# A recommendation tower on one core: four one-hot tables of the first pair are gathered, and the last pair's order is changed

## The diff under test

In the first pair the last four small tables are gathered by GpSimd for both tiles (eight gathers, turns X0 and X1) and transposed, instead of being compared and multiplied; the tables are still loaded and split for the later pairs. Clearing `inter` moves from VectorE to ScalarE, which also copies all blocks of the first two units. The first layer's weights pass through three buffers instead of five places, and w2 is loaded once all seven parts are split. In the last pair three of B's transposes stand ahead of the second unit and ScalarE's copy of B4 ahead of that unit's copies; units 2 and 3 of that pair are halved between ScalarE and VectorE; its layer 1 has a bank for each chunk, and layer 2 waits chunk by chunk.

```diff
+EXTRA = 4
+FIRST = SMALL - EXTRA
+TURN_ORDER_0 = ["A0", "S2", "A1", "S4", "A2", "A3", "A4", "X0", "X1", "B0", "B1", "B2", "B3", "B4"]
...
         def stage_w1(j):
-            at = (hid1, hid1, w2_sb, w2_sb, hid2, hid1, hid1)[j]
-            first = (0, 2, 0, 2, 0, 0, 2)[j]
-            return at[:, first:first + 2, :].rearrange("p c b -> p (c b)")
+            at = (w2_sb[:, 0:2, :], w2_sb[:, 2:4, :], hid2[:, :, :])[j % 3]
+            return at.rearrange("p c b -> p (c b)")
...
@@ SyncE @@
+            for j in range(SLOT):
+                if j >= 3:
+                    sp.wait_ge(w1_split, j - 2)
                 sp.dma_start(stage_w1(j), w1[:, j, :]).then_inc(w1_in[j], 16)
+                if j == 2:
+                    load_ctx(0)
+                    load_ids(3, 1)
...
+            sp.wait_ge(w1_split, SLOT)
+            sp.dma_start(w2_sb[:, :, :], w2).then_inc(weights_in, 16)
...
@@ GpSimd @@
+                if t == 0:
+                    for x in range(2):
+                        for i in range(EXTRA):
+                            k = FIRST + i
+                            gather(extra_rows(x, i), small_tables[k].rearrange("p (c d) -> (p c) d", d=DIM),
+                                   x * EXTRA + i, extra_in[x])
...
@@ TensorE @@
             def layer2(s, g):
-                pe.wait_ge(layer1_out, (g + 1) * H_CHUNKS)
                 for j in range(H_CHUNKS):
+                    if s == 0 and j >= 1:
+                        pe.wait_ge(layer1_out, g * H_CHUNKS + (j + 1))
...
+                else:
+                    transpose(1, 1, g)
+                    layer2(1, g - 1)
+                    transpose(1, 2, g)
+                    transpose(1, 3, g)
+                    multiply(1, g)
+                    transpose(1, 4, g)
...
-            for k in range(0, SMALL, 2):
+            for k in range(0, FIRST, 2):
                 pe.wait_ge(table_split, k + 1)
                 look_up_even(k, 0)
                 pe.wait_ge(table_split, k + 2)
                 look_up_odd(k + 1, 0)
...
+                transpose(0, k // 2, 0)
+            transpose(0, 3, 0)
             transpose(0, 4, 0)
+            transpose_extra(0)
+            multiply(0, 0)
+            transpose_extra(1)
             transpose(1, 0, 0)
-            multiply(0, 0)
+            multiply(1, 0)
             transpose(1, 1, 0)
-            multiply(1, 0)
+            look_up_even(0, 1)
             transpose(1, 2, 0)
-            look_up_even(0, 1)
+            look_up_odd(1, 1)
             transpose(1, 3, 0)
-            look_up_odd(1, 1)
             transpose(1, 4, 0)
+            pe.wait_ge(table_split, SMALL)
             pe.wait_ge(w1_split, SLOT)
             pe.wait_ge(weights_in, 16 * 4)
...
-            for c in range(H_CHUNKS):
-                layer1(c, g)
+            layer1(0, g)
+            layer1(1, g)
+            layer1(2, g, ps_t[0])
+            layer1(3, g, ps_t[1])
+            pe.wait_ge(layer1_out, g * H_CHUNKS + 2)
...
@@ ScalarE @@
+            def last_tile_b(g):
+                copy_tile(1, 0, g)
+                unit(0, g)
+                copy_tile(1, 1, g)
+                copy_tile(1, 2, g)
+                copy_tile(1, 3, g)
+                split_high(0, g)
+                copy_tile(1, 4, g)
+                unit(1, g)
+                split_high(1, g)
...
+            act.wait_ge(zero_made, 1)
+            act.wait_ge(table_split, SMALL)
+            nc.scalar.copy(inter[:, :, :].rearrange("p m b -> p (m b)"), zero[:, :].to_broadcast([P, SLOT * WIDE])
+                           ).then_inc(inter_zero, 1)
+            copy_extra(0)
+            act.wait_ge(sides_in, 16)
+            high_weights(0)
+            high_weights(1)
+            high_weights(2)
             act.wait_ge(inter_zero, 1)
-            act.wait_ge(sides_in, 16)
-            for j in range(SLOT):
+            unit(0, 0, range(QUADS))
+            copy_extra(1)
+            copy_tile(1, 0, 0)
+            split_high(0, 0)
+            unit(1, 0, range(QUADS))
+            copy_tile(1, 1, 0)
+            split_high(1, 0)
+            for j in range(3, SLOT):
                 high_weights(j)
...
+            last_units(g, (2, 3))
...
@@ VectorE @@
             split_table(4)
+            compare(5, 0)
             split_table(5)
-            compare(5, 0)
-            split_table(6)
-            split_table(7)
-            compare(6, 0)
-            split_table(8)
-            compare(7, 0)
-            split_table(9)
-            dve.wait_ge(table_split, SMALL)
-            nc.vector.memset(inter[:, :, :], 0.0).then_inc(inter_zero, 1)
-            compare(8, 0)
-            compare(9, 0)
+            for n in range(FIRST, SMALL):
+                split_table(n)
             compare(0, 1)
             compare(1, 1)
-            for j in range(SLOT):
+            split_weights(0)
+            split_weights(1)
+            split_weights(2)
+            split_low(0, 0)
+            compare(2, 1)
+            split_low(1, 0)
+            for j in range(3, SLOT):
                 split_weights(j)
...
-            unit(2, g)
+            unit(2, g, (0, 1))
             split_low(2, g)
-            unit(3, g)
+            unit(3, g, (0, 1))
```

More of the change, by code:

```diff
@@ L27 @@
 LARGE = FEATURES - SMALL
+EXTRA = 4
+FIRST = SMALL - EXTRA
+IDS_AT = 2 * EXTRA
 TURNS = (LARGE + 3) // 4
@@ L31 @@
 TURN_BANK["S0"] = TURN_BANK["B1"]
+TURN_ORDER_0 = ["A0", "S2", "A1", "S4", "A2", "A3", "A4", "X0", "X1", "B0", "B1", "B2", "B3", "B4"]
+TURN_BANK_0 = dict(zip(TURN_ORDER_0, [TURN_BANK[name] for name in TURN_ORDER]), S0=TURN_BANK["S0"])
 PAIR_TURNS = len(TURN_ORDER)
-A_TURNS = TURN_ORDER.index("A4") + 1
 STAGES = 4
@@ L41, in turn_slots, with turns_of, behind_first, compared @@
     return min(4, LARGE - 4 * k)
+def turns_of(g):
+    first = isinstance(g, int) and g == 0
+    return (TURN_ORDER_0, TURN_BANK_0) if first else (TURN_ORDER, TURN_BANK)
 def turns_until(name, g):
-    return (g + 1) * PAIR_TURNS + TURN_ORDER.index(name) + 1
+    return (g + 1) * PAIR_TURNS + turns_of(g)[0].index(name) + 1
 def turns_before(name, g):
[L49 to L53, removed]
-    return g * PAIR_TURNS + same[-1] + 1
+    order, bank = turns_of(g)
+    at = order.index(name)
+    same = [i for i in range(PAIR_TURNS) if bank[order[i]] == bank[name]]
+    if same[0] < at:
+        return (g + 1) * PAIR_TURNS + max(i for i in same if i < at) + 1
+    return g * PAIR_TURNS + same[-1] + 1
+def behind_first(name, g):
+    order, bank = turns_of(g)
+    return name == [turn for turn in order if bank[turn] == bank["S0"]][0]
+def compared(k, g):
+    return k if isinstance(g, int) and g == 0 else g * SMALL - EXTRA + k
 def tower(nc, ids, ids_small, large_tables, small_tables, ctx_t, w1, w1_sides, b1, w2, b2, w3, out):
@@ L109, in tower @@
         const_zero = sem("const_zero")
+        zero_made = sem("zero_made")
         const_made = sem("const_made")
@@ L114, in tower @@
         looked_up = sem("looked_up")
+        extra_done = sem("extra_done")
+        extra_in = [sem(f"extra_in_{s}") for s in range(2)]
         rows_in = [[sem(f"rows_in_{s}_{k}") for k in range(TURNS)] for s in range(2)]
@@ L159, in load_ids @@
             def load_ids(k, g):
-                n = g * SMALL + k
-                if n >= IDS:
-                    sp.wait_ge(onehot_ready, n - IDS + 1)
+                if (k, g) == (0, 1):
+                    sp.wait_ge(onehot_ready, compared(IDS, 0) + 1)
+                elif g > 0 or k >= IDS:
+                    before = (k - IDS, g) if k >= IDS else (k + (IDS if g > 1 else 0), g - 1)
+                    sp.wait_ge(onehot_ready, compared(*before) + 1)
                 sp.dma_start(ids_wide[:, k % IDS, :],
@@ L173, in load_ctx @@
                 sp.dma_start(inter[CTX_AT:P, SLOT - 1, :], ctx_t[:, g * WIDE:(g + 1) * WIDE]).then_inc(ctx_in, 16)
-            sp.dma_start(ids_sb[:, 0:2 * LARGE], ids[:, 0:2 * LARGE]).then_inc(ids_first, 16)
+            sp.dma_start(ids_sb[:, 0:IDS_AT + 2 * LARGE], ids[:, 0:IDS_AT + 2 * LARGE]).then_inc(ids_first, 16)
             load_ids(0, 0)
+            load_table(0)
             load_ids(1, 0)
-            load_table(0)
             load_table(1)
-            for k in range(2, IDS):
-                load_ids(k, 0)
+            load_ids(2, 0)
             load_table(2)
+            load_ids(3, 0)
             load_table(3)
-            for n in range(STAGES, SMALL):
-                if n + 1 < SMALL:
-                    load_ids(n + 1, 0)
+            load_ids(4, 0)
+            sp.wait_ge(table_split, 1)
+            load_table(4)
+            load_ids(5, 0)
+            sp.dma_start(sides[:, :, :], w1_sides).then_inc(sides_in, 16)
+            for n in range(5, SMALL):
                 sp.wait_ge(table_split, n - STAGES + 1)
                 load_table(n)
-            sp.dma_start(sides[:, :, :], w1_sides).then_inc(sides_in, 16)
-            for j in range(5):
```

(142 more changed lines are left out.)

35 lines of the change are left out of this document (13 added, 22 removed).

## The computation

```python
e = jnp.stack([tbl_0[ids[:, 0]], ..., tbl_26[ids[:, 26]]], axis=1)   # 2048 x 27 x 128
z = einsum('bnd,bmd->bnm', e, e)[:, i, j]                             # i < j: 351 values
h = jnp.concatenate([z, dense_ctx], axis=1)                           # 367 values
h = jnp.maximum(h @ W_top1 + b_top1, 0.0)                             # 512
h = jnp.maximum(h @ W_top2 + b_top2, 0.0)                             # 256
y = h @ W_top3
```

## Baseline

| what | value |
|---|---|
| time, median of 3 runs | 396.69 us (396.57 to 399.46) |
| the profiled execution's own time | 398.65 us |
| its span | 396.7 us |
| TensorE matmul busy | 343.7 us (87%) |
| VectorE busy | 293.0 us (74%) |
| GpSimd busy | 264.0 us (67%) |
| ScalarE busy | 191.0 us (48%) |
| granted TensorE clock, 40 to 80 us, each 10 us | 0.69, 0.97, 0.66, 0.83 |
| granted TensorE clock, 370 to 380 and 380 to 397 us | 0.74, 0.85 |
| one steady pair (83.05 to 341.49 us, six pairs) | 43.07 us |
| the load of w2, from issue to landing (median) | 4.1 us |
| loads of the tables and of most w1 parts (medians) | 8.5 to 9.4 us |

### One profiled run, no edit

One profiled execution on the slowest core, in us unless ns is written; L12 is line 12 of the kernel. 1 busy time (PEld: TensorE's weight loads), 2 busy tenths in 40 slices (PEclk: granted clock), 3 DMA queues, 4 the chain that ended last, 5 costly groups with the idle time before them and its releaser, 6 DMA issues.

```text
span 396.7 us, 14609 instructions
## 1 busy us (share of the span) xinstructions
PE 343.7 (87%) x6288; PEld 323.8 (82%) x6288; DVE 293.0 (74%) x378; ACT 191.0 (48%) x515; POOL 264.0 (67%) x280
## 2 busy tenths in 40 slices
PE   0765676799899999999999999999999999999566
PEld 0764666699789998899889988999889988998465
DVE  4798788677688787977698679878797769773521
ACT  2345157453358327552566425833665156544740
POOL 6787777777777777777777777777777777710000
PEclk9999796899999999999999999999999999999869
DMA  5989149533323432333333332244234333200000
GB/s 177 279 254 323 48 114 157 125 87 85 96 58 77 109 90 69 77 93 85 87 80 77 94 97 57 75 105 91 66 79 96 85 87 80 71 18 2 6 0 2
DMA packets 24233, 37.24 MB, mean 94 GB/s; under 512 B 6672, under 2 KB 17552, under 8 KB 24208
## 3 DMA queue, kind: packets, MB, share of 16 engines
q0 software_dynamic: 8704, 17.84, 19.0%
q1 hardware_dynamic: 15360, 18.92, 17.9%
q10 hardware_dynamic: 144, 0.12, 0.1%
HBM read 36.85 MB, written 0.01 MB: 93 GB/s over the span
## 4 chain that ended last, share of the span: by engine, by line
PE 75%; DVE 10%; ACT 5%; DMA 4%; issue 4%; SPq 0%; DVEq 0%; ACTq 0%
PE ps_t L247 36%; PE ps_h L286 14%; PE ps_g L272 12%; DVE onehot L488 9%; PE ps_h L294 7%; PE ps_t L262 6%; DMA stage<-small 4%; ACT inter L136 2%; ACT emb L379 1%; DVE table_l L496 1%; DMA hid<-w 1%; ACT table_h L401 1%; ACT w_sb L405 0%; ACT inter_h L392 0%; SPq L163 0%
## 5 line engine op out<-in xcount | busy, mean ns | idle before, releaser
L230 POOL DMA_INDIRECT rows<-tbl,ids_sb x272 | 263.1, 967 | 84.0 <-issue 80.8
L488 DVE TENSOR_TENSOR onehot<-ids_wide,ps_rows 128x2048 fp32r<-128x2048 int32 (+1 forms) x80 | 190.0, 2390 | 41.9 <-PE ps_t L247 37.7
L247 PE MATMUL ps_t<-onehot,table_h 128*128 128x256 f32 x672 | 176.9, 299 | 28.1 <-DVE table_l L496 13.9
L247 PE MATMUL ps_t<-onehot,table_l 128*128 128x256 f32 x672 | 170.7, 290 | 0.0
L247 PEld LDWEIGHTS ps_t<-onehot,table_h 128*128 128x128 f32 x672 | 133.5, 199 | 32.3 <-issue 22.0
L247 PEld LDWEIGHTS ps_t<-onehot,table_l 128*128 128x128 f32 x672 | 133.9, 199 | 0.0
L136 ACT COPY inter<-ps_g 27x112 f32<-27x112 f32 x320 | 77.0, 241 | 44.1 <-PE ps_g L272 39.6
L136 DVE COPY inter<-ps_g 27x112 f32<-27x112 f32 x192 | 50.1, 261 | 27.3 <-PE ps_g L272 25.1
L272 PE MATMUL ps_g<-emb 128*27 128x27 f32 x4096 | 53.3, 195 | 15.4 <-issue 6.1
L272 PEld LDWEIGHTS ps_g<-emb 128*27 128x27 f32 x4096 | 44.6, 106 | 25.7 <-issue 20.9
L372 ACT COPY emb<-ps_t 128x512 f32<-128x512 f32 x33 | 27.8, 841 | 63.6 <-PE ps_t L247 63.5
(11 more groups left out here) (22 smaller groups left out, 75.4 us busy)
## 6 DMA issues: line engine op xcount, KB each, us to landing
ids_wide<-ids_small SPq DMA_DIRECT2D x80, 128.0 KB
rows<-tbl,ids_sb POOLq DMA_INDIRECT x272, 2.8
stage<-small SPq DMA_DIRECT2D x8, 512.0 KB, 9.4
stage<-small SPq DMA_DIRECT2D x2, 640.0 KB, 8.5
hid<-w SPq DMA_DIRECT2D x5, 256.0 KB, 8.6
w_sb<-w SPq DMA_DIRECT2D x2, 256.0 KB, 8.9
w_sb<-w SPq DMA_DIRECT2D x1, 512.0 KB, 4.1
inter<-dense_ctx SPq DMA_DIRECT2D x8, 32.0 KB, 1.8
```

Of the source, the lines that this page charges most:

```text
L230: nc.gpsimd.indirect_dma_start(rows[:, s, i, :], None, large_tables[i], bass.IndirectOffsetOnAxis(ap=ids_sb[:, t * LARGE + i:t * LARGE + i ...
L247: last = nc.tensor.matmul(to, part[:, CHUNK_AT[k] + c, :], onehot[:, k % 2, c, :], start=(c == 0 and part is table_h), stop=(c == TABLE_CH ...
L488: nc.vector.tensor_tensor(onehot[:, k % 2, 0:n, :], ids_wide[:, k % IDS, :].unsqueeze(1).to_broadcast([P, n, WIDE]), ps_rows[:, first:firs ...
```

## Measured

Run time went up by 0.93%.

The kernel after took 402.00 us (median of 4 runs, 400.50 to 402.26), the kernel before 396.63 us (median of 4 runs, 394.62 to 399.46). The ratio is 1.0093, with a 95% interval of 1.0050 to 1.0135: slower, by just under 1%. The profiled execution of after took 402.1 us, its span is 400.2 us.

The account below looks back on a forecast made before the run. TensorE was taken to bound the six steady pairs, unchanged; start and end gains gave 396.7 - 6 - 4.5 = 386 us. Predicted 386.5 us, likely between 381.5 and 392; faster by over 1% 0.83.

Parts of the forecast that it names:

- Four comparisons leave the path: Start, first pair: four comparisons (10 us) and their look-ups go; last table's split at 39 us, first multiply at 42, 11 us earlier.
- The loop opens near 64 us: Start up to the loop over pairs: the loop opens near 64 us instead of about 70, 6 us gained.
- The counterargument: Start: w1 and w2 land 8 to 9 us after issue, loop opens at 75 us, TensorE at lower clock, 400 us.
- The pairs between keep their time: Six steady pairs between start and drain: they keep their instructions and TensorE's bound.
- The extra gathers add 10 us to GpSimd's queue: GpSimd's queue: eight extra gathers move its end from 348.8 to near 359 us, no wait yet, but capping the gain.
- ScalarE's extra copies cost 4 us: Start: ScalarE copies both first units alone, 8 copies of 0.24 us more for each, giving back 4 us.
- The end gains 4.5 us: Last pair and drain: 4 us saved up to layer 1 and just before it, half a microsecond at layer 2.

## Afterwards

### Why the prediction was wrong

Forecast was 386.5 us, faster by some 10 us: 6 at the start, 4.5 at the end, nothing lost between. Measured was 402.0 us, slower by a ratio of 1.0093.

**The main cause of the slowdown** is the order in which the weights come in. The loop over pairs cannot open before the second layer's weights (w2) are loaded; these wait for all seven splits of the first layer's weights, which now pass through three buffers; and the splits of parts 3 to 6 stand on VectorE behind a comparison that waits for TensorE's first look-up of the next pair. VectorE sat idle for 9.16 us ahead of that comparison. TensorE then waited 4.83 us for ScalarE's copies, which stand behind the rounding of the late last part, and 4.07 us for w2. With the same work and only those splits (and on ScalarE their roundings) moved forward, the kernel took 393.36 us, a ratio of 0.9923 (0.9891 to 0.9954) to the kernel before; with VectorE's order alone changed it took 396.29 us, a ratio of 0.9986 (0.9957 to 1.0014). That accounts for the whole slowdown of 0.9%, not for the whole 15.5 us between forecast and result; the points below name the rest. Loading the weights through five places again was not tried.

Point by point:

- *Four comparisons leave the path, the first multiply begins 11 us earlier, at 42 us.* The time is right, at 42.60 us, 10.6 us earlier; its reason is not, and that is luck. The forecast let the last table's split and the clearing set it. These were done at 37.1 and 38.9 us; TensorE waited 8.48 us for the extra gathers' rows, up to 40.69 us, a wait that the forecast did not have.
- *The loop opens near 64 us.* Wrong; it opened at 73.42 us. This is the step that failed. The chain of loads had been seen, last w1 part after a split, w2 after all splits. But the split was placed right behind ScalarE's copies, where its data is ready; it runs where VectorE's program has it, two waits later. The last w1 load was issued at 64.80 us, some 6 us after ScalarE had rounded the part whose split it needed.
- *The counterargument, loads that land 8 to 9 us after their issue, loop at 75 us, lower clock, 400 us.* Its mark, its low clock (0.58 between 70 and 80 us) and its time came nearly true, its mechanism didn't: the two loads landed 2.75 and 3.77 us after their issue, but were issued late. That is luck too.
- *The pairs between keep their time.* Nearly: six steady rounds took 0.7 us more. But the loop's first stretch, from its first multiply to the last comparison of its first round, took 28.8 us instead of 26.1, which the forecast had at nothing.
- *The extra gathers add 10 us to GpSimd's queue, and this matters only at its end.* Wrong. GpSimd's last gather moved by 13.2 us (from 347.82 to 361.03), and the end never waited for it. But tile B's rows of the first pair stand behind the extra ones in the same queue. With half of the extra gathers left out, the kernel took 398.75 us, a ratio of 1.0035 (1.0000 to 1.0070), whose interval overlaps that of the changed kernel; with the weights early as well, 388.56 us, 0.9781 (0.9714 to 0.9848), 1.4% less than with the weights early alone. This second cost was hidden behind the first; part of it may be the loads of w2 and ids, beside which the late gathers then run. The Trainium skill, "DMA: Bandwidth & Descriptors", section "Issuing engine by pattern", gives indirect transfers to GpSimd; the trace agrees, all 280 gathers lie in its one queue, one every 1.25 us in a quiet stretch.
- *ScalarE's extra copies cost 4 us.* Near: with half of the copies back on VectorE the loop opened 3.2 us earlier in the trace, and the ratio fell to 1.0035 (1.0002 to 1.0069), which does not clear the changed kernel's interval.
- *The end gains 4.5 us.* Mis-sized. With the end's changes alone the kernel took 395.62 us, a ratio of 0.9962 (0.9923 to 1.0001), and the stretch from the last comparison on was 2.5 us shorter in that trace, against 4.5 forecast. Halving ScalarE's copies made VectorE's the longer half; in the changed kernel its eight copies of a unit take 2.19 us and a subtraction of 0.62 us stands between the units, and the chain of the end runs through them. ScalarE's rounding follows them, then layer 1. TensorE's last multiply is a near rival for that path: it paused for 2.24 us up to 380.66 us, without a releaser in the profile, and ended at 382.36 us, just ahead of the last copies.

VectorE's timeline at the end of the changed kernel shows this:

```profile
378.90 2.18 DVE L158 COPY inter<-ps_g 27x112 f32<-27x112 f32 x8
381.77 0.63 DVE L622 TENSOR_TENSOR inter_l<-inter,inter_h 128x448 fp32r<-128x448 f32 x1 [0.69 <-ACT inter_h L457]
382.43 2.19 DVE L158 COPY inter<-ps_g 27x112 f32<-27x112 f32 x8
```

Left open: what TensorE waited for in the 2.76 us within a multiply of the loop's first round (at 79.16 us; the kernel before has 1.97 us there). The profile names no releaser, and it was not tried. In both kernels one transfer of instructions begins in this stretch, so TensorE may have waited for the program's code; that isn't shown.

### What to carry to other kernels

When a buffer is made smaller or shared, follow the whole chain of its reloads through the program order of every engine on it: a short operation runs where its queue has it, not when its data is ready. When an engine with a free-running queue (here the gathers) gets extra work, price it at the next item behind that work, not only at the end of the queue. After removing a wait, read the new chain before pricing the next step: the second cause here was worth 0.6%, not clear of noise, before the first was mended and 1.4% after.

### What the runs showed of the hardware

A gather takes longer when VectorE subtracts beside it. In the changed kernel the gathers that followed one another in a quiet stretch took 0.94 us each and began 1.25 us apart; the eight extra ones, issued between 26.69 and 40.41 us, took up to 2.21 us, and all eight took 14 us instead of 10. Four of the eight were long (1.78, 1.97, 2.21 and 1.87 us). Each of these four began within one of VectorE's subtractions that split the tables, and ended 0.8 us after it, as these rows of the two engines' timelines show:

```profile
33.43 1.49 DVE L598 TENSOR_TENSOR table_l<-stage,table_h 128x1280 fp32r<-128x1280 f32 x1 [2.27 <-ACT table_h L468]
33.53 2.21 POOL L254 DMA_INDIRECT hid<-small,ids_sb  x1 [0.30 <-issue]
35.61 1.49 DVE L598 TENSOR_TENSOR table_l<-stage,table_h 128x1280 fp32r<-128x1280 f32 x1 [0.68 <-ACT table_h L468]
36.05 1.87 POOL L254 DMA_INDIRECT hid<-small,ids_sb  x1 [0.30 <-issue]
```

The subtractions end at 34.92 and 37.10 us, the gathers at 35.74 and 37.92. The other four, at 26.69, 32.29, 38.22 and 39.47 us, began while VectorE compared or was idle, and took 0.94 us. So the length goes with VectorE's subtractions and not simply with the loads of tables and weights; no run varied either by itself. The first four extra gathers had left GpSimd by 33.23 us, and TensorE had their rows at 40.7.

The loop's first stretch, from its first multiply to the last comparison of its first round, differs by more than its work. Four traces have a wait of 3.5 to 4.1 us for w2 right ahead of the loop: the changed kernel, and it with three of VectorE's splits moved forward, with VectorE sharing the first units' copies, or without half of the extra gathers. They needed 28.4 to 28.8 us. The four without that wait needed 26.1 us (the kernel before), 27.2 us (it with the new end alone), 25.3 us (the changed kernel with the weights early) and 24.4 us (with the weights early and half of the extra gathers left out). The granted clock over this stretch was 0.84 to 0.89 in the first four, and 0.93, 0.94, 0.89 and 1.00 in the others. That the wait for w2 costs this time isn't shown: the pause without a releaser named above lies in the same stretch and took 2.0 to 3.2 us in the first four, and 2.0, 2.1, nothing and 0.7 us in the others.
